# Gated cross-attention and routed expert block: eight staging places for expert weights, early zero rows, and one-tile-per-partition tables

## The chip, the cores and the metric

The kernel runs on one core of one Trainium2 chip. The metric is the device time of one execution in microseconds (us). Engines are called as the profile calls them: PE (TensorE matmuls; PEld its weight loads), DVE (VectorE), ACT (ScalarE), POOL (GpSimd) and SP (SyncE, which issues DMAs). A name with a q behind it (SPq, ACTq) is an engine's own sequencer, which runs register and DMA-issuing instructions.

## The reference

32 sequences of 112 tokens with 256 features pass through two residual blocks, all in float32:

```
x = x + tanh(g0) * relu( (relu(q k^T)/16 + mask) v )     q from layernorm(x), k and v from the context (375 rows)
h = layernorm(x)
a = 16-head softmax attention over h, followed by an output projection
p = softmax(a @ router_w + router_b); the two largest of 8, renormalised, are the token's weights
x = x + tanh(g1) * ( h + 0.3 * sum over the two experts of weight * (gelu(a @ w1[e] + b1[e]) @ w2[e] + b2[e]) )
```

The last sum is what matters here. Each of the 32 x 112 = 3584 tokens goes to two of eight experts, so 7168 rows have to be sorted by expert, multiplied by that expert's two matrices, and added back to their tokens.

## The kernel before

**Batches.** A software pipeline runs over the 32 batches (112 tokens each; every engine has its own copy of the loop, `pipeline`). It does both attentions and the routing. For each batch DVE adds the batch's counts to a running place per expert (`run`, L1232 and, for the last four batches, `last_place`, L1354), turns them into two destination rows per token (`slots`), and POOL scatters the token's 128 latent values, its weight and its token number (a row of 130 numbers, 520 bytes) to `rows_d` in HBM, two indirect DMAs per batch (L1592, and L1634 in `last_scatter`). Expert e owns the rows from e * CAP on. The last four batches are called W, X, Y and Z and are written out by hand behind the loop. Between their steps PE folds the output projection into the experts' first matrices (`weight_fold`, L809), ACT copies the results back (`folded`, L1064), and PE transposes the first bias (L879).

**Zero rows.** An expert's rows are worked in tiles of 128, so the last tile of each expert must be filled up with zero rows. When the last batch is placed, DVE writes the eight end places to `zidx` (L1451). SP writes 128 zero rows behind the ends of experts 0 to 3 (L460 to L462), ACT those of experts 4 to 7 (L1094 to L1097). Each value is read with a register load first. All eight raise `s_pad`.

**Tables.** DVE then works out, for all 63 possible tiles, which expert a tile belongs to and at which row of `rows_d` it starts (L1453 to L1488). Every one of the 128 partitions does the whole of it along the free dimension: the two largest steps are 63 tiles x 8 experts = 504 numbers wide. Partition 0's results become `table_e` and `table_r`, which all engines read with register loads. SP waits for both tables, for all scatters and for `s_pad` (L463 to L466) before it loads the first tile.

**Tiles.** `tile_pipeline` runs over NT = 63 tiles of 128 rows; PE works on three tiles at a time. For tile t:

- SP loads the 128 rows into one of XR = 8 places (`load_tile`, L480; the trace names the tile kpT, whose memory it uses). From the ninth tile on it first waits until the place's former tile, t - 8, has been transposed (`s_xtT`) and its output scatter has landed (`s_ysc`, L476 and L477).
- The expert's folded first matrix (128 x 512, 256 KB) is copied from SBUF to SBUF into one of WR = 4 staging places (`stage_expert`, L472; w<-w in the trace). ACT issues the copies of tiles 0 to 3 (L1104 to L1106), SP all later ones.
- PE transposes the rows (L906), DVE copies them (L1506), PE multiplies by the staged matrix (L899), ACT applies Gelu (L1117), PE multiplies by the second matrix (L912, for tile t - 1), DVE adds the bias and multiplies by the token's weight (L1510, L1515), and POOL scatters the 128 x 256 result to `y_d` (L1665).

**The order on SP.** One queue issues copies and row loads alternately, in this order (AHEAD = XR - WR = 4):

```
with sp.Fori(XR, NT // XR * XR - XR + 1, XR) as t:
    for k in range(XR):
        stage_expert(t + (k - AHEAD), k + AHEAD)
        load_tile(t + k, k)
```

So the copy of tile t - 4 stands directly in front of the row load of tile t, and behind the row load of tile t - 1. The code of a wait against a register that is made from an expression puts the arithmetic in front of the wait. `held` (L379 to L383) puts such a value into a register of its own, and the wait on `s_started`, which is always fulfilled by then, stands between.

**The end.** After the last scatter has landed SP reads `y_d` back in 16 pieces (L499), DVE adds them to the tokens (L1523, L1525), and ACT writes the output (L1124).

## Time and profile before

| what | value |
|---|---|
| median of 3 runs | 748.32 us (745.0 to 749.07) |
| the profiled execution's own time | 749.41 us |
| its span, from the first to the last instruction | 747.2 us |
| instructions | 19886 |
| busy: PE, PEld | 664.2 us (89%), 581.3 us (78%) |
| busy: DVE, ACT, POOL | 479.1, 410.4, 378.7 us |
| mean granted TensorE clock | 0.969 of full speed |
| moved by DMA | 71.65 MB, 96 GB/s on average |

The profiled execution is one run of the program with the hardware profiler on. Its own time stands 1.1 us above the median of the three. The span leaves out what lies before the first and behind the last instruction (2.2 us here). In the listings the first column is the start in us from the beginning of the span and the second the duration in us. Matmul ends are modelled, and in fp32 each matmul is two instructions in the trace, so "x8" under L899 is four matmuls of one tile.

### The profile page before, as it was taken

The page shows a single profiled execution, that of the slowest core. Times are in us where ns is not written, and L with a number is a line of the kernel's source. Part 1 is how long each engine was busy: PE and PEld are TensorE (multiplying, and loading weights), DVE is VectorE, ACT ScalarE, POOL GpSimd, SP SyncE. Part 2 cuts the span into 40 slices and gives each one's busy share as a digit, 9 for nine tenths or more (in the row PEclk, how much of TensorE's full clock was granted, in tenths as well). Part 3 has the DMA queues.
Part 4 walks back from the last instruction along what each step waited for, and adds up shares of the span by engine and source line. Part 5 has one row for each costly group of instructions (what it writes and reads, how often), then busy time and mean ns, then how long its engine had stood idle before and what let it go on. Part 6 is the DMA issues. An engine that isn't in the chain of part 4 may idle for free.

```text
span 747.2 us, 19886 instructions
## 1 busy us (share of the span) xinstructions
PE 664.2 (89%) x5701; PEld 581.3 (78%) x5702; DVE 479.1 (64%) x1551; ACT 410.4 (55%) x1029; POOL 378.7 (51%) x583
## 2 busy tenths in 40 slices
PE   1999999999999999999999998878999999999800
PEld 1889989989988988988988997437778788778700
DVE  4258888888888888888888887852333333333356
ACT  2367777777777776776777775533333333333300
POOL 2356677667677676676676675521323333333300
PEclk9999999999999999999999999997999999999955
DMA  6346511111111111111111100023443443444299
GB/s 180 119 162 222 176 43 60 33 39 60 33 39 60 33 39 60 33 39 60 33 39 56 37 16 11 11 61 116 147 152 134 146 140 135 141 143 150 90 273 317
DMA packets 50884, 71.65 MB, mean 96 GB/s; under 512 B 7588, under 2 KB 29986, under 8 KB 50722
## 3 DMA queue, kind: packets, MB, share of 16 engines
q1 hardware_dynamic: 32626, 44.55, 18.6%
q10 hardware_dynamic: 13152, 15.62, 6.4%
q0 software_dynamic: 5072, 11.08, 4.5%
q8 instruction: 16, 0.26, 0.1%
q14 instruction: 18, 0.15, 0.1%
HBM read 39.43 MB, written 16.19 MB: 74 GB/s over the span
## 4 chain that ended last, share of the span: by engine, by line
PE 75%; DMA 12%; issue 4%; SPq 3%; DVE 3%; ACT 1%; ACTq 1%; POOL 1%; POOLq 0%; DVEq 0%
PE pa L554 10%; PE sc L912 8%; PE sc L624 6%; PE pm L660 6%; PE pm L691 5%; PE pa L899 5%; PE pm L514 5%; DMA w<-w 4%; PE pm L668 4%; DMA y_d<-vp,kpT 4%; DMA pT<-y_d 4%; PE pa L708 4%; PE sc L531 3%; PE pa L599 3%; PE pa L597 3%
## 5 line engine op out<-in xcount | busy, mean ns | idle before, releaser
L1117 ACT ACTIVATE pT<-pa,b1T 128x128 f32<-128x128 f32 x252 | 71.8, 368 | 130.0 <-PE pa L899 130.0
L1665 POOL DMA_INDIRECT y_d<-vp,kpT x63 | 61.6, 978 | 150.1 <-DVE vp L1515 145.2
L912 PE MATMUL sc<-w,pT 128*128 x504 | 123.1, 388 | 1.4 <-issue 0.9
L912 PEld LDWEIGHTS sc<-w,pT 128*128 128x128 f32 x504 | 91.3, 191 | 16.8 <-issue 4.6
L1510 DVE TENSOR_TENSOR vp<-sc,b 128x256 f32<-128x256 f32 x63 | 26.8, 425 | 103.7 <-PE sc L912 103.7
L899 PEld LDWEIGHTS pa<-pT,w 128*128 128x128 f32 x504 | 64.6, 196 | 24.2 <-issue 19.5
L899 PE MATMUL pa<-pT,w 128*128 128x128 f32 x504 | 71.1, 285 | 10.1 <-DMA w<-w 8.5
L1601 POOL TENSOR_SCALAR kx_lo<-k_lo,con 128x112 fp32r<-128x112 f32 x124 | 68.2, 563 | 8.3 <-DVE k_lo L1276 7.1
L1592 POOL DMA_INDIRECT rows_d<-row,slots x56 | 55.6, 992 | 29.8 <-issue 24.9
L1196 DVE TENSOR_TENSOR pT<-sc,mx 112x896 f32<-112x896 f32 x60 | 65.5, 1092 | 2.9
L1189 DVE TENSOR_REDUCE mx<-sc 112x8 f32<-112x896 f32 x60 | 64.9, 1082 | 0.5
L1565 POOL TENSOR_TENSOR ctx_lo<-ctx_in,ctx_hi 128x750 fp32r<-128x750 f32 x32 | 53.1, 1659 | 19.8 <-ACT ctx_hi L948 14.8
L624 PE MATMUL sc<-con,pT 112*112 112x112 f32 x480 | 55.9, 259 | 0.0
L599 PE MATMUL pa<-wv_hi,ctx_lo 128*125 128x256 f32 x192 | 54.3, 283 | 0.0
L597 PE MATMUL pa<-wv_hi,ctx_hi 128*125 128x256 f32 x192 | 54.1, 282 | 0.0
L598 PE MATMUL pa<-wv_lo,ctx_hi 128*125 128x256 f32 x192 | 54.0, 281 | 0.0
L660 PE MATMUL pm<-qpT,kpT 128*125 128x112 f32 x384 | 49.3, 278 | 0.8 <-ACT qpT L974 0.8
L624 PEld LDWEIGHTS sc<-con,pT 112*112 112x112 f32 x480 | 49.0, 134 | 0.1
L691 PE MATMUL pm<-vp,lgT 125*112 125x256 f32 x192 | 46.8, 380 | 0.4 <-DVE lgT L1249 0.4
L660 PEld LDWEIGHTS pm<-qpT,kpT 128*125 128x125 f32 x384 | 44.5, 189 | 0.9 <-ACT qpT L974 0.9
L1014 ACT ACTIVATE kx_hi<-k_hi,con 128x112 fp32r<-128x112 f32 x124 | 37.7, 385 | 0.0
L554 PE MATMUL pa<-ctx_hi,wk_hi 128*128 128x376 f32 x128 | 36.2, 365 | 0.5 <-issue 0.5
(269 smaller groups left out, 1634.8 us busy)
## 6 DMA issues: line engine op xcount, KB each, us to landing
w<-w SPq DMA_DIRECT2D x59, 256.0 KB
ctx_in<-in_ctx SPq DMA_DIRECT2D x32, 375.0 KB, 3.1
w<-in_w ACTq DMA_DIRECT2D x4, 2048.0 KB, 10.5
kpT<-rows_d SPq DMA_DIRECT2D x63, 65.0 KB, 1.9
xs<-in_x SPq DMA_DIRECT2D x32, 112.0 KB, 2.0
pT<-y_d SPq DMA_DIRECT2D x8, 448.0 KB, 6.1
out<-xb ACTq DMA_DIRECT2D x16, 224.0 KB, 6.1
vp<-y_d SPq DMA_DIRECT2D x4, 448.0 KB, 6.0
```

The lines of the kernel that those rows point to most:

```text
L554: last = mm(pa[:, m, 0:S2E], w[:, d, m * 128:(m + 1) * 128], x[:, u(0), d, :], start=start and d == 0, stop=stop and d == DC - 1)
L597: mm(o, ctx_hi[:, u(0), d, c * KP:(c + 1) * KP], wv_hi[:, d, :], start=False, stop=False)
L599: return mm(o, ctx_lo[:, u(0), d, c * KP:(c + 1) * KP], wv_hi[:, d, :], start=False, stop=d == DC - 1)
L624: last = nc.tensor.transpose(sc4[0:S, 2 * half_ + h // SH, (h % SH) * S:(h % SH + 1) * S], probs[:, 8 * half_ + h, :], ident[0:S, 0:S])
L660: last = mm(pm[1][0:KP, c * S:(c + 1) * S], kpT[:, u(0), d, c * KP:(c + 1) * KP], qpT[:, u(0), d, :], start=d == 0, stop=d == DC - 1)
L691: last = mm(pm[1][0:S, 0:D], lgT[:, u(0), c, :], vp[:, u(0), c, :], start=c == 0, stop=c == KC - 1)
L899: last = mm(pa[:, v, f * TILE:(f + 1) * TILE], w1s[:, k, f * 128:(f + 1) * 128], xtT[:, v, :], start=True, stop=True)
L912: last = mm(pt[:, v1, 0:D], hT[:, v1, f, :], w2[:, bass.ds(e, 1), f, :].rearrange("p o f -> p (o f)"), start=f == 0, stop=f == FC - 1)
L1117: last = a(hT[:, v, f, :], pa[:, v, f * TILE:(f + 1) * TILE], ACT.Gelu, bias=b1T[:, bass.ds(e, 1), f:f + 1].rearrange("p o f -> p (o f)"))
L1189: v.tensor_reduce(mx[:, u(2), 8 * half_:8 * half_ + 8], sc4[0:S, g, 0:SH * S].rearrange("p g (j t) -> p g j t", j=SH), AX.X, ALU.max).then ...
L1196: return v.tensor_tensor(probs[:, 8 * half_:8 * half_ + 8, :].rearrange("p (g j) t -> p g j t", g=2), sc4[0:S, g, 0:SH * S].rearrange("p g ...
L1601: last = g.tensor_scalar(kx_lo[:, j, :], k_lo[:], con[:, C_SELQ + j:C_SELQ + j + 1], None, ALU.mult)
```

## The change

WR grows from 4 to 8, so there are as many staging places as row places. SP issues the copy of tile t and then the row load of tile t; ACT issues the copies of tiles 0 to 3, SP those of 4 to 7 among its first loads. Their waits take their values through `held`. `zidx` is taken after batch W; SP alone writes the zero rows, 512 behind each expert's place at that time, in eight DMAs, and POOL waits for them before it scatters batch X. CAP grows by 128 rows for that. The tables are worked out with tile p on partition p (8 numbers wide), two matmuls turn them into rows of partition 0, and DVE copies these out of PSUM.

```diff
 FC = F // 128
 T = B * S
 TILE = 128
-CAP = T + TILE
+CAP = T + 2 * TILE
 NT = (2 * T + E * (TILE - 1)) // TILE
 ROW = LAT + 2
 C_W, C_DST = LAT, LAT + 1
 XR = 8
-WR = 4
+WR = 8
...
-        cnt_k = free2[:, 2 * NT * E:2 * NT * E + E * (T // TILE)].rearrange("p (e k) -> p e k", e=E)
+        part_k = sb("part_k", [128, E])
+        round_k = sb("round_k", [128, E])
+        step_e = sb("step_e", [128, E])
         ntile = sb("ntile", [128, E])
         ends = sb("ends", [128, E])
-        ge = free2[:, 0:NT * E].rearrange("p (t e) -> p t e", e=E)
-        gc = free2[:, NT * E:2 * NT * E].rearrange("p (t e) -> p t e", e=E)
-        scratch = lambda k: free2[:, (2 * NT + T // TILE) * E + k * NT:(2 * NT + T // TILE) * E + (k + 1) * NT]
-        tile_s, tile_v, tile_k, tile_ev = scratch(0), scratch(1), scratch(2), scratch(3)
-        tile_e = sb("tile_e", [128, NT])
-        tile_er = sb("tile_er", [128, NT])
-        tile_r = sb("tile_r", [128, NT])
-        tile_rv = sb("tile_rv", [128, NT])
+        ge = sb("ge", [128, E])
+        gc = sb("gc", [128, E])
+        tile_s = sb("tile_s", [128, 1])
+        tile_v = sb("tile_v", [128, 1])
+        tile_e = sb("tile_e", [128, 1])
+        tile_r = sb("tile_r", [128, 1])
+        tile_c = sb("tile_c", [128, 2])
...
             sp.wait_ge(s_zidx, 1)
-            for e in range(E // 2):
-                r = sp.value_load(zidx[0:1, e:e + 1], min_val=e * CAP, max_val=e * CAP + T)
-                nc.sync.dma_start(rows_d[bass.ds(r, TILE), :], zrow[:]).then_inc(s_pad, 16)
+            for e in range(E):
+                r = sp.value_load(zidx[0:1, e:e + 1], min_val=e * CAP, max_val=e * CAP + (B - 3) * S)
+                nc.sync.dma_start(rows_d[bass.ds(r, 4 * TILE), :].rearrange("(k p) n -> p k n", k=4),
+                                  zrow[:].unsqueeze(1).broadcast_to([128, 4, ROW])).then_inc(s_pad, 16)
             sp.wait_ge(s_table, 2)
...
-                sp.wait_ge(s_h1, t - WR + 1)
+                if not (isinstance(t, int) and t < WR):
+                    n0 = held(sp, t - WR + 1)
+                    sp.wait_ge(s_started, 1)
+                    sp.wait_ge(s_h1, n0)
                 nc.sync.dma_start(w1s[:, u % WR:u % WR + 1, :], w1f[:, bass.ds(e, 1), :]).then_inc(s_w1s[u % WR], 16)
 
             def load_tile(t, u):
                 if not (isinstance(t, int) and t < XR):
-                    sp.wait_ge(s_xtT, t - XR + 1)
-                    sp.wait_ge(s_ysc[u % 2], 8 * (t - XR - u % 2) + 16)
+                    n0 = held(sp, t - XR + 1)
+                    n1 = held(sp, 8 * (t - XR - u % 2) + 16)
+                    sp.wait_ge(s_started, 1)
+                    sp.wait_ge(s_xtT, n0)
+                    sp.wait_ge(s_ysc[u % 2], n1)
                 r = sp.value_load(table_r[0:1, t:t + 1] if isinstance(t, int) else table_r[0:1, bass.ds(t, 1)],
                                   min_val=0, max_val=(E - 1) * CAP + T)
                 nc.sync.dma_start(xt[:, u, :], rows_d[bass.ds(r, TILE), :]).then_inc(s_xt[u], 16)
 
-            AHEAD = XR - WR
             for k in range(XR):
+                if k == XR // 2:
+                    sp.wait_ge(s_w1f_sb, E)
                 load_tile(k, k)
+                if k >= XR // 2:
+                    stage_expert(k, k)
             with sp.Fori(XR, NT // XR * XR - XR + 1, XR) as t:
                 for k in range(XR):
-                    stage_expert(t + (k - AHEAD), k + AHEAD)
+                    stage_expert(t + k, k)
                     load_tile(t + k, k)
-            for t in range(NT // XR * XR, NT + AHEAD):
-                if t - AHEAD < NT:
-                    stage_expert(t - AHEAD, t - AHEAD)
-                if t < NT:
-                    load_tile(t, t % XR)
+            for t in range(NT // XR * XR, NT):
+                stage_expert(t, t % XR)
+                load_tile(t, t % XR)
...
+            pe.wait_ge(s_avT_sb, B)
+            pe.wait_ge(s_tev, 1)
+            mm(pa[0:1, 0, 0:128], tile_c[:, 0:1], ident, start=True, stop=True)
+            pe.wait_ge(s_trv, 1)
+            mm(pa[0:1, 0, 128:256], tile_c[:, 1:2], ident, start=True, stop=True).then_inc(s_turn, 1)
...
-            act.wait_ge(s_zidx, 1)
-            for e in range(E // 2, E):
-                r = act.value_load(zidx[0:1, e:e + 1], min_val=e * CAP, max_val=e * CAP + T)
-                nc.scalar.dma_start(rows_d[bass.ds(r, TILE), :], zrow[:]).then_inc(s_pad, 16)
             for e in (6, 7):
                 folded(e)
             a(warm[:], eps[:], ACT.Gelu)
 
             act.wait_ge(s_table, 2)
             act.wait_ge(s_w1f_sb, E)
-            for t in range(WR):
+            for t in range(XR // 2):
                 e = act.value_load(table_e[0:1, t:t + 1], min_val=0, max_val=E - 1)
                 nc.scalar.dma_start(w1s[:, t:t + 1, :], w1f[:, bass.ds(e, 1), :]).then_inc(s_w1s[t], 16)
...
             last_place(W)
+            dve.wait_ge(s_run, W + 1)
+            v.tensor_copy(zidx[:], run[0:1, W % 2, :]).then_inc(s_zidx, 1)
             last_logits(X)
...
             end = run[:, (B - 1) % 2, :]
+            big = float(2 ** 23)
+            P = con[:, C_P:C_P + 1]
             dve.wait_ge(s_run, B)
-            v.tensor_copy(zidx[:], end[0:1, :]).then_inc(s_zidx, 1)
-
             v.tensor_tensor(cnt[:], end, con[:, C_BASE:C_BASE + E], ALU.subtract).then_inc(s_cnt, 1)
             dve.wait_ge(s_cnt, 1)
-            v.tensor_tensor(cnt_k, cnt[:].unsqueeze(2).broadcast_to([128, E, T // TILE]),
-                                con[:, C_K:C_N].unsqueeze(1).broadcast_to([128, E, T // TILE]), ALU.is_gt).then_inc(s_cntk, 1)
+            v.tensor_scalar(part_k[:], cnt[:], 1.0 / TILE, 0.5 - 0.5 / TILE, ALU.mult, ALU.add).then_inc(s_cntk, 1)
             dve.wait_ge(s_cntk, 1)
-            v.tensor_reduce(ntile[:], cnt_k, AX.X, ALU.add).then_inc(s_ntile, 1)
+            v.tensor_scalar(round_k[:], part_k[:], big, None, ALU.add).then_inc(s_cntk, 1)
+            dve.wait_ge(s_cntk, 2)
+            v.tensor_scalar(ntile[:], round_k[:], -big, None, ALU.add).then_inc(s_ntile, 1)
             dve.wait_ge(s_ntile, 1)
             v.tensor_tensor_scan(ends[:], ones8[:], ntile[:], 0.0, ALU.mult, ALU.add).then_inc(s_ends, 1)
+            v.tensor_scalar(step_e[:], ntile[:], -float(TILE), float(CAP), ALU.mult, ALU.add).then_inc(s_tk, 1)
             dve.wait_ge(s_ends, 1)
-            J = con[:, C_J:C_J + NT]
-            ends_b = ends[:].unsqueeze(1).broadcast_to([128, NT, E])
-            v.tensor_tensor(ge, J.unsqueeze(2).broadcast_to([128, NT, E]), ends_b, ALU.is_ge).then_inc(s_ge, 1)
+            v.tensor_scalar(ge[:], ends[:], P, None, ALU.is_le).then_inc(s_ge, 1)
             dve.wait_ge(s_ge, 1)
-            v.tensor_reduce(tile_e[:], ge, AX.X, ALU.add).then_inc(s_te, 1)
-            v.tensor_tensor(gc, ge, ends_b, ALU.mult).then_inc(s_gc, 1)
-            dve.wait_ge(s_gc, 1)
-            v.tensor_reduce(tile_s, gc, AX.X, ALU.max).then_inc(s_ts, 1)
-
+            v.tensor_reduce(tile_e[:], ge[:], AX.X, ALU.add).then_inc(s_te, 1)
+            dve.wait_ge(s_tk, 1)
+            v.scalar_tensor_tensor(out=gc[:], in0=ge[:], scalar=1.0, in1=step_e[:], op0=ALU.mult, op1=ALU.mult,
+                                   accum_out=tile_s[:]).then_inc(s_ts, 1)
             dve.wait_ge(s_te, 1)
-            v.tensor_scalar(tile_v, tile_e[:], float(E) - 0.5, None, ALU.is_lt).then_inc(s_tv, 1)
+            v.tensor_scalar(tile_v[:], tile_e[:], float(E) - 0.5, None, ALU.is_lt).then_inc(s_tv, 1)
             dve.wait_ge(s_ts, 1)
-            v.tensor_tensor(tile_k, J, tile_s, ALU.subtract).then_inc(s_tk, 1)
+            v.scalar_tensor_tensor(out=tile_r[:], in0=P, scalar=float(TILE), in1=tile_s[:],
+                                   op0=ALU.mult, op1=ALU.add).then_inc(s_tr, 1)
             dve.wait_ge(s_tv, 1)
-            v.tensor_tensor(tile_ev, tile_e[:], tile_v, ALU.mult).then_inc(s_tev, 1)
-            dve.wait_ge(s_tk, 1)
-            dve.wait_ge(s_tev, 1)
-            v.tensor_scalar(tile_er[:], tile_e[:], float(CAP), None, ALU.mult).then_inc(s_ter, 1)
-            v.tensor_copy(table_e[:], tile_ev[0:1, :]).then_inc(s_table, 1)
-            dve.wait_ge(s_ter, 1)
-            v.scalar_tensor_tensor(out=tile_r[:], in0=tile_k, scalar=float(TILE), in1=tile_er[:],
-                                       op0=ALU.mult, op1=ALU.add).then_inc(s_tr, 1)
+            v.tensor_tensor(tile_c[:, 0:1], tile_e[:], tile_v[:], ALU.mult).then_inc(s_tev, 1)
             dve.wait_ge(s_tr, 1)
-            v.scalar_tensor_tensor(out=tile_rv[:], in0=tile_r[:], scalar=end[:, 0:1], in1=tile_v,
+            v.scalar_tensor_tensor(out=tile_c[:, 1:2], in0=tile_r[:], scalar=end[:, 0:1], in1=tile_v[:],
                                    op0=ALU.subtract, op1=ALU.mult).then_inc(s_trv, 1)
-            dve.wait_ge(s_trv, 1)
-            v.tensor_scalar(table_r[:], tile_rv[0:1, :], end[0:1, 0:1], None, ALU.add).then_inc(s_table, 1)
+            dve.wait_ge(s_turn, 1)
+            v.tensor_copy(table_e[:], pa[0:1, 0, 0:NT]).then_inc(s_table, 1)
+            v.tensor_scalar(table_r[:], pa[0:1, 0, 128:128 + NT], end[0:1, 0:1], None, ALU.add).then_inc(s_table, 1)
...
             last_scatter(W)
             last_row(Y)
+            pool.wait_ge(s_pad, 16 * E)
             last_scatter(X)
```

## Rows read from the trace of the kernel before

**Rows 1.** The page's first part: busy time, share of the span, and instructions.
```profile
PE 664.2 (89%) x5701; PEld 581.3 (78%) x5702; DVE 479.1 (64%) x1551; ACT 410.4 (55%) x1029; POOL 378.7 (51%) x583
```

**Rows 2.** Busy time by stretch; the last three columns are granted clock, DMA share, GB/s.
```profile
502.90:513.20 10.30, 6.21 (x23) 5.34 (x24) 0.88 (x3) 2.28 (x8) 0.00 (x0) 0.50 0.50 154
...
519.00:702.00 183.00, 172.61 (x990) 144.80 (x989) 61.98 (x174) 66.36 (x233) 56.97 (x59) 1.00 0.41 143
...
706.60:711.10 4.50, 0.00 (x0) 0.00 (x0) 0.98 (x2) 0.00 (x0) 1.95 (x2) 1.00 0.01 0
```

**Rows 3.** Timeline of PE: first matmuls of tiles 0, 2, 53, 54 and 62.
```profile
507.00 2.05 PE L899 MATMUL pa<-pT,w 128*128 128x128 f32 x8 [0.60 <-DVE pT L1506]
...
514.19 1.05 PE L899 MATMUL pa<-pT,w 128*128 128x128 f32 x8
...
676.04 1.05 PE L899 MATMUL pa<-pT,w 128*128 128x128 f32 x8
...
678.77 1.05 PE L899 MATMUL pa<-pT,w 128*128 128x128 f32 x8
...
702.05 1.05 PE L899 MATMUL pa<-pT,w 128*128 128x128 f32 x8
```

**Rows 4.** Waits from 535 to 690 us: total us, times, longest us.
```profile
PE pa L899 <- DMA w<-w: 7.6, 19, 0.7
```

**Rows 5.** The chain that ended last, one turn of it in the tile stage.
```profile
547.50 2.84 DMA y_d<-vp,kpT
...
552.45 0.05 SPq L472
...
552.55 2.98 DMA w<-w
```

**Rows 6.** Timeline of SP's DMA issues: two row loads with one copy between them.
```profile
671.90 0.35 SPq L480 DMA_DIRECT2D kpT<-rows_d  x1
...
674.43 0.35 SPq L480 DMA_DIRECT2D kpT<-rows_d  x1
```

**Rows 7.** The chain that ended last, between the last batch and the first tile.
```profile
499.57 2.90 DMA rows_d<-zrow
...
503.27 2.44 DMA kpT<-rows_d
...
505.96 0.46 PE pm L906
```

**Rows 8.** Timeline of DVE: placing of batch W, then the first, two inner and last table steps.
```profile
471.78 0.16 DVE L1354 TENSOR_TENSOR run<-pa,run 128x8 f32<-128x8 f32 x1
...
495.17 0.15 DVE L1453 TENSOR_TENSOR cnt<-run,con 128x8 f32<-128x8 f32 x1
...
496.20 0.17 DVE L1460 TENSOR_TENSOR_SCAN ends<-ones,ntile 128x8 f32<-128x8 f32 x1
496.41 0.68 DVE L1464 TENSOR_TENSOR vp<-con,ends 128x504 f32<-128x504 f32 x1
...
500.42 0.24 DVE L1488 TENSOR_SCALAR table_r<-tile_rv,run 1x63 int32<-1x63 f32 x1
```

**Rows 9.** Timelines of PE and ACT: bias transposes, and the last two folds.
```profile
497.86 1.04 PE L879 MATMUL sc<-con,b1r 128*128 128x128 f32 x8
...
499.94 1.09 ACT L1064 ACTIVATE w<-pm 128x512 f32<-128x512 f32 x2 [4.86 <-issue]
```

**Rows 10.** DMA issues: min, median, max ns of a large one, and the page's landing times.
```profile
L940 ACTq DMA_DIRECT2D w<-in_w x4: 374/390/410, 29.6 to 69.1; - x4
...
pT<-y_d SPq DMA_DIRECT2D x8, 448.0 KB, 6.1
```

**Rows 11.** Timeline of POOL: both scatters of batch X, the first of batch Z.
```profile
482.99 0.96 POOL L1634 DMA_INDIRECT rows_d<-row,slots  x1 [2.40 <-DVE slots L1361]
484.25 0.94 POOL L1634 DMA_INDIRECT rows_d<-row,slots  x1 [0.30 <-issue]
...
495.47 1.09 POOL L1634 DMA_INDIRECT rows_d<-row,slots  x1 [2.23 <-DVE slots L1361]
```

More of the change, by code:

```diff
@@ L352, in flamingo_block @@
         s_tv = sem("s_tv")
+        s_turn = sem("s_turn")
         s_tk = sem("s_tk")
```

## The prediction

> **What bounds the kernel now.** I read the page first. PE is busy for 89% of the span [rows 1], so whatever helps must either shorten PE's work or close its gaps. Busy time by stretch shows where gaps can be. The tile stage runs from about 507 to 706.6 us, and between 519 and 702 us PE is busy for 172.6 of 183.0 us, at the full granted clock [rows 2]. That seems to leave 10 us to win, but a busy PE is not a PE at its own pace, so I went to the timeline of PE and took the distance from one tile's first matmul to the next one's [rows 3]. From tile 2 (514.19) to tile 62 (702.05) it is 187.86 us for 60 tiles, 3.13 us each. From tile 53 to tile 54 it is 2.73 us, with copies and scatters under way as everywhere. Ten of the 57 distances from tile 5 on are 2.78 us or less, the rest up to 4.0 us.
>
> The waits name the holder: PE waits for the copy of the staged matrix, w<-w, 19 times between 535 and 690 us [rows 4]. The sum shown, 7.6 us, is less than the loss, because a PE that had to stop also issues its next weight loads and matmuls uncovered. The chain that ended last shows the ring [rows 5]: the output scatter of a tile goes out at 547.50 and has landed at 550.34; SP, which waited for it in front of a row load, issues that load and then the copy at 552.55; the copy has landed at 555.53, and PE starts on it. The copy waits for nothing but its place in SP's order: by the code it needs only that tile t - 4 left its staging place. It stands behind the row load of tile t + 3, and that one waits for the scatter of tile t - 5. So tile t starts when the scatter of tile t - 5 has landed, plus 5.2 us (550.34 to 555.53). Five tiles for one turn of the ring, at 3.13 us each, make a turn of 15.7 us; PE's pace needs only 13.7.
>
> Ahead of the tiles PE stands still from 498.9 [rows 9] to 505.96. The chain there is zero rows (issued 499.57, landed 502.47), then the first row load (issued 503.27), then PE's transpose at 505.96 [rows 7].
>
> **The change, part by part.**
>
> *Eight staging places.* The copy of tile t is now issued where that of tile t - 4 was, four tiles earlier: 4 x 2.73 = 10.9 us of air where it was about 2 us late. The row load keeps its place and its waits. In the same ring it needs: scatter of tile t - 8 landed, 1.1 us for SP to read the table and issue, 2.4 us to land [rows 7]. Scatters land some 10.4 us after their tile's first matmul (from the second-matrix matmuls two tiles later, then DVE, POOL and the 2.84 us of [rows 5]); with 3.5 us this is 13.9 us, against seven tiles and 0.9 us (20.0) until PE transposes it. It has 6 us. DVE's wait for an output place (scatter of tile t - 2, wanted at about 11.8, there at 10.4) has 1.4 us. So nothing else is late at 2.73, and the ten short distances show that PE, DVE, ACT and POOL can hold it. 60 x (3.13 - 2.73): 187.86 - 163.8 = **24.1 us less**.
>
> *SP's own pace.* This is what was cover and may lose it. With one copy and one load per tile SP needs at least 2.53 us (671.90 to 674.43) [rows 6], nearly PE's 2.73. The change adds three values put into registers and two waits on `s_started` per tile. The trace shows small queue instructions at 0.05 us plus 0.05 us to the next [rows 5]. Below, most of them replace arithmetic that is there now: 0.1 us (a gain I exclude, since a turn loses no instruction of its own). Above, five whole ones: 0.5 us. That gives 2.6 to about 3.1 us. I take 2.8. SP starts its eighth load when scatter 0 has landed, some 7 us before PE needs it, and can fall behind by that much over 54 tiles, 0.13 us each. Up to 2.86 us a tile it costs nothing; beyond, 54 x (pace - 2.73) - 7.
>
> *The first loads.* SP now alternates four loads with four loads and copies. At 1.2 to 1.3 us each, load and copy of tile 7 go out 14 us after the first load; PE wants them after about 20. Nothing.
>
> *Zero rows.* Four DMAs leave ACT, four leave SP's critical stretch, and eight larger ones go out on SP, which has nothing else to do then. Batch W is placed at 471.94 [rows 8]; `zidx` follows at 472.5. An issue does not grow with the pieces: 0.37 to 0.41 us for 2 MB [rows 10]. So eight times 1.11 us, the last at 481.5. One of 266 KB lands after between 2.9 us (65 KB, [rows 7]) and 6.1 us (448 KB, [rows 10]): 484.4 to 487.6; I take 485.3, near the first, as one follows another only every 1.1 us. POOL is the queue behind the new wait. Its scatter of batch X, 482.99 now [rows 11], moves to 485.3. Behind it stand the row of Z, which DVE wants by 494, and the scatters of Y and Z. Scatter X goes out in two DMAs 1.26 us apart [rows 11] and I give the second 2.8 us to land, as in [rows 5]: 4.1 us. The row of Z takes 0.6 us and scatter Y 2.5: all done by 492.5, and scatter Z comes at 495.47 [rows 11]. So the wait is free until the zero rows land at about 488.3. No loss, at the upper bound either.
>
> *Tables.* DVE needs 5.5 us from 495.17 to 500.66 now [rows 8]. A step on 8 numbers takes 0.21 us (496.20 to 496.41), one on 504 0.7 [rows 8]. Six small steps, then four with a scalar or a sum at an estimated 0.25 each: the second column is ready at about 497.3. But PE comes to the turning matmuls only behind the bias transposes, at 498.9 [rows 9]. Two fp32 matmuls with 128 columns (at 0.26 us each, as four of them take 1.05 in [rows 3]): 499.4. Two short copies on DVE: the tables stand at 499.8, 0.85 us earlier, not the 3 us that DVE alone would give.
>
> *The start of the tiles.* What ended the wait was not the tables but the zero rows (502.47). Next late are the tables: 499.8, then 0.2 for the semaphore and 0.8 for the table load and issue (502.47 to 503.27), so the row load goes out at 500.8, lands after 2.44, and PE starts at 503.5 instead of 505.96: **2.4 us less**. ACT, rid of four DMAs, does the last two folds [rows 9] at 498 instead of 499.94; its first copy goes out at 500.7 and is there for the first matmul at 504.6. Nothing.
>
> *PE's clock.* It is granted at half (1.2 GHz) from 502.9 to 513.2, during 6.2 us of PE work [rows 2]; PE had been idle since 498.9 [rows 9]. At the end PE is idle from 706.6, and the stretch up to 711.1 is still granted at full [rows 2]. So it fell after 4.0 and after 4.5 us of idleness. The new gap is 499.4 to 503.5, 4.1 us: on the edge. If it falls as before and stays low as long, more work lies in the slow stretch, since PE starts earlier: I take 0.9 us back, a gain of 1.5 at the start. The Trainium skill (TensorE: Matmul & The Clock Gate, Part 1) says that the monitor's window runs freely and is not reset by a kernel, so that the place of the transition varies from run to run. By that both outcomes could turn up in runs of one kernel.
>
> Sum against the profiled execution: 749.41 - 24.1 - 1.5 = 723.8 us. That execution stands 1.1 us above the median of the runs, 748.32, so I forecast **722.7 us**.
>
> **The rivals.**
>
> *The clock does not fall.* For it: the gap is 4.1 us, and the clock was still full 4.0 us into each of the two gaps that the trace has. Against it: it did fall within half a microsecond of that. Then tiles 0 to 2 take about 4.4 us (0.9 + 0.75 for the first turn of transpose, copy and matmul, then 2.73) instead of 7.19 (507.00 to 514.19), and the 0.9 us are not lost: 3.7 us less, **719 us**.
>
> *SP becomes the bound.* At 3.0 us a tile the formula gives 54 x 0.27 - 7 = 7.6 us: **730 us**. For it: 2.53 us now and added instructions. Against it: part of them replaces arithmetic, and the air at the start.
>
> *Something else keeps the pace.* If scatters land later when tiles come closer (143 GB/s now, 165 then), DVE's 1.4 us go first and a tile takes 2.9 us: 60 x 0.17 = 10 us, **733 us**. Against it: the short distances come in pairs with all transfers running.
>
> *Slower: SP at 3.4 us a tile.* Same place as above, with register loads that slow down (they vary), 54 x 0.67 - 7 = 29 us: **752 us**. The forecast's whole gain is gone at 3.3 us a tile, 0.8 above what SP needs now. Five instructions at 0.1 do not reach it.
>
> *The change doesn't do what it says*: the copy still waits for a scatter, since it stands behind the load of tile t - 1. That is true, but it is now the scatter of tile t - 9.
>
> **How the numbers follow.** Forecast 0.45, clock stays up 0.30, SP at about 3.0 us 0.12, another pace-holder 0.09, slower 0.02, nothing gained 0.02. The range must take in the first three: 717 us (719 with 2 us of spread; the three runs span 4 us) to 731. About 3.7 us (0.5%) is what a measurement of this kernel can tell from no change. Faster by more: 0.96; within: 0.02; slower by more: 0.02.
>
> **What would show it.** In the tile stage: distances of 2.73 to 2.8 us throughout, no wait of PE for w<-w, SP waiting for scatters in nearly every turn. If SP is the bound, its issues are evenly 2.8 to 3.0 us apart, without a wait, and late tiles wait for kpT<-rows_d. At the start: PE's first transpose near 503.5, table_r from DVE near 499.8, zero rows landed near 485, POOL's scatter X right behind. The granted clock of the stretch from 503 to 513 tells the first rival. The forecast is wrong if distances stay at 3 us or more, or if the first transpose comes after 505.

## The result and the profile after

The changed kernel takes **720.31 us** (median of 4 runs, 719.63 to 721.74) against 748.23 us for the kernel before beside it (4 runs, 745.0 to 749.07). The ratio is 0.9635, with a 95% interval of 0.9616 to 0.9655. 722.7 us (717 to 731) was forecast. The profiled execution took 720.33 us, with a span of 718.2 against 747.2, so **29.0 us** are to be found.

The page. PE's share of the span and of the chain that ended last has grown, and the DMA share of the chain, 12% before, is 4%. (First the chain's shares before; then, for the changed kernel, busy us, share and instructions by engine, and the chain's shares.)

```profile
PE 75%; DMA 12%; issue 4%; SPq 3%; DVE 3%; ACT 1%; ACTq 1%; POOL 1%; POOLq 0%; DVEq 0%
...
PE 652.2 (91%) x5705; PEld 584.0 (81%) x5706; DVE 478.2 (67%) x1551; ACT 411.2 (57%) x1029; POOL 378.5 (53%) x583
...
PE 90%; DMA 4%; DVE 2%; issue 1%; ACT 1%; ACTq 1%; POOL 1%; SPq 0%; POOLq 0%; DVEq 0%
```

**The tile stage.** The timeline of PE (start, duration, engine, line). L914 is the first matrix's matmul, L899 in [rows 3]. The first two lines are tiles 2 and 3, the next two tiles 45 and 46 and their work between, then two tiles in the region where distances vary, and last tile 62:

```profile
509.95 1.05 PE L914 MATMUL pa<-pT,w 128*128 128x128 f32 x8
512.68 1.05 PE L914 MATMUL pa<-pT,w 128*128 128x128 f32 x8
...
627.31 1.05 PE L914 MATMUL pa<-pT,w 128*128 128x128 f32 x8
628.20 0.27 PE L921 MATMUL pm<-con,kpT 128*128 128x128 f32 x1
628.62 1.99 PE L927 MATMUL sc<-w,pT 128*128 x8
630.45 1.05 PE L914 MATMUL pa<-pT,w 128*128 128x128 f32 x8
...
647.27 1.05 PE L914 MATMUL pa<-pT,w 128*128 128x128 f32 x8
650.29 1.05 PE L914 MATMUL pa<-pT,w 128*128 128x128 f32 x8
...
675.04 1.05 PE L914 MATMUL pa<-pT,w 128*128 128x128 f32 x8
```

From tile 2 (509.95) to tile 62 (675.04) it is 165.09 us instead of 187.86: **22.8 us less**, 2.75 us a tile. Up to tile 45 every distance is 2.73 us (as 509.95 to 512.68); between tiles 45 and 56 six are longer, 2.81 to 3.14 us (627.31 to 630.45, 647.27 to 650.29). At 2.73 throughout it would be 163.8, so 1.3 us were lost there.

The waits of the stretch from 505 to 676 us (us in total, times, longest). No row of it names w<-w, which stood there 19 times before [rows 4]. What PE still waits for has no releaser in the profile:

```profile
PEld sc L927 <- issue: 0.8, 3, 0.4
PEld pa L914 <- issue: 0.8, 1, 0.8
...
PE pa L914 <- issue: 0.4, 1, 0.4
```

SP's queue has no wait for a scatter, here or in any turn. Copy and row load go out by turns, a pair in 2.73 us here (642.66 to 645.39); from tile 16 to tile 56 a pair takes 2.85 us on average, worked out from the starts of the row loads (before: 3.18). Seven of eight pairs take 2.80 us on average. Every eighth, in which SP's loop over eight tiles comes round (its branch is L497), takes 3.2 to 3.5 us (628.06 to 631.29):

```profile
628.06 0.34 SPq L489 DMA_DIRECT2D kpT<-rows_d  x1
...
631.29 0.34 SPq L489 DMA_DIRECT2D kpT<-rows_d  x1
...
642.66 0.35 SPq L489 DMA_DIRECT2D kpT<-rows_d  x1
643.94 0.52 SPq L478 DMA_DIRECT2D w<-w  x1
645.39 0.34 SPq L489 DMA_DIRECT2D kpT<-rows_d  x1
```

**The start.** The chain there (start, duration, what), which [rows 7] showed for before. The tables end the wait, no longer the zero rows:

```profile
498.53 0.21 DVE table_e L1494
498.74 0.20 DVE table_r L1495
...
499.69 1.78 DMA kpT<-rows_d
...
501.70 0.31 PE pm L921
```

The first row load goes out at 499.69 (503.27 before) and PE's first transpose is at 501.70 (505.96). The timelines of DVE and PE confirm who is late for the tables. DVE has its column at 496.18 and waits 2.35 us, since PE comes to the two turning matmuls only behind the bias transposes (L889):

```profile
495.96 0.22 DVE L1491 SCALAR_TENSOR_TENSOR tile_c<-tile_r,run,tile_v 128x1 f32<-128x1 f32 x1
...
498.53 0.21 DVE L1494 CAST table_e<-pa 1x63 int32<-1x63 f32 x1 [2.35 <-PE pa L895]
```

```profile
496.93 1.04 PE L889 MATMUL sc<-con,b1r 128*128 128x128 f32 x8
497.90 0.38 PE L893 MATMUL pa<-con,tile_c 128*1 128x128 f32 x2
498.12 0.38 PE L895 MATMUL pa<-con,tile_c 128*1 128x128 f32 x2
501.70 0.30 PE L921 MATMUL pm<-con,kpT 128*128 128x128 f32 x1 [3.21 <-DMA kpT<-rows_d]
```

POOL's timeline: the scatter of batch X stood 5.24 us behind the zero rows, that of Z comes at 494.55 and waits for its own slots, as before ([rows 11]: 495.47):

```profile
486.48 0.95 POOL L1641 DMA_INDIRECT rows_d<-row,slots  x1 [5.24 <-DMA rows_d<-zrow]
...
494.55 0.94 POOL L1641 DMA_INDIRECT rows_d<-row,slots  x1 [1.27 <-DVE slots L1372]
```

Busy time by stretch (stretch, its length, PE, PEld, DVE, ACT, POOL busy, granted clock, DMA share, GB/s), as in [rows 2]. The clock is at half for 6.8 us instead of 10.2:

```profile
498.50:502.30 3.80, 0.30 (x1) 0.14 (x1) 0.59 (x4) 0.73 (x2) 0.00 (x0) 1.00 0.33 104
502.30:509.10 6.80, 6.07 (x23) 5.37 (x24) 0.78 (x3) 2.29 (x8) 0.00 (x0) 0.50 0.57 193
512.00:630.00 118.00, 117.85 (x733) 108.71 (x733) 45.97 (x129) 49.55 (x174) 42.71 (x44) 1.00 0.47 161
```

Tile 2 starts at 509.95 instead of 514.19, 4.2 us earlier. Batch Z was placed at 493.69 instead of 494.61, so 0.9 of them belong to the batches and **3.3** to the start. From tile 62 to the end of the span it takes 43.1 us instead of 45.1: 2.0. So the 29.0 us are 22.8 (tiles) + 3.3 (start) + 0.9 (batches) + 2.0 (end).

### The profile page after: what moved, and what is told of

It reads as the page before. It is cut to its first block, busy times and chain, and to the rows that moved or that the text cites. A ratio compares the mean times of both kernels' runs of the same rounds, so it can differ in the third digit from the quotient of the medians.

```text
span 718.2 us, 19983 instructions
## 1 busy us (share of the span) xinstructions
PE 652.2 (91%) x5705; PEld 584.0 (81%) x5706; DVE 478.2 (67%) x1551; ACT 411.2 (57%) x1029; POOL 378.5 (53%) x583
## 4 chain that ended last, share of the span: by engine, by line
PE 90%; DMA 4%; DVE 2%; issue 1%; ACT 1%; ACTq 1%; POOL 1%; SPq 0%; POOLq 0%; DVEq 0%
PE sc L927 15%; PE pa L564 10%; PE pa L914 8%; PE sc L634 6%; PE pm L670 6%; PE pm L701 6%; PE pm L524 5%; PE pm L678 4%; PE pa L718 4%; PE sc L541 4%; DMA pT<-y_d 3%; PE pa L609 3%; PE pa L607 3%; PE pa L608 3%; PE pm L680 2%; PE pa L606 2%
## 5 line engine op out<-in xcount | busy, mean ns | idle before, releaser
L927 PE MATMUL sc<-w,pT 128*128 x504 | 120.5, 383 | 0.2
L927 PEld LDWEIGHTS sc<-w,pT 128*128 128x128 f32 x504 | 91.6, 192 | 11.2 <-issue 0.8
L914 PEld LDWEIGHTS pa<-pT,w 128*128 128x128 f32 x504 | 67.6, 196 | 4.7 <-issue 0.8
L914 PE MATMUL pa<-pT,w 128*128 128x128 f32 x504 | 68.4, 280 | 1.0 <-DVE pT L1513 0.6
```

The costliest lines, as they stand in the source:

```text
L914: last = mm(pa[:, v, f * TILE:(f + 1) * TILE], w1s[:, k, f * 128:(f + 1) * 128], xtT[:, v, :], start=True, stop=True)
L927: last = mm(pt[:, v1, 0:D], hT[:, v1, f, :], w2[:, bass.ds(e, 1), f, :].rearrange("p o f -> p (o f)"), start=f == 0, stop=f == FC - 1)
```

## The experiments

Two theories on the tile stage. The first: before, the copy was late for its place in SP's order alone, and eight places mend that. The second, formed when the first traces were in: after the change SP's own pace, 2.85 us for a copy and a row load, holds PE from about tile 45 on. It went like this: SP starts some 8 us ahead, loses 0.12 us to PE with every tile, and the time from the issue of a row load to its transpose on PE shrinks from 8.3 us (tile 8) to 5.0 (tile 31) and 2.8 (tile 46). There PE's distances begin to grow, and in this kernel it does not go below 2.7. The rivals: DMA traffic or scatters hold the late tiles, or PE's own weight loads.

In the summaries below T2 and T62 are the starts of the first matmul of tiles 2 and 62, and "air" is the shortest time from a row load's issue to its transpose, from tile 8 on. The ratios are to the kernel before in the same group of runs. Its medians were 749.59 us in the first group of kernels (`staging_only`, `start_only`, `four_places_earlier`, `clock_filler`) and 748.84 us in the other two, so across groups the ratios compare better than the times.

### One part of the change at a time

**staging_only**: the kernel before with the eight places, the new order on SP and the waits through `held` that belong to them; zero rows, tables and CAP stay.

```diff
-WR = 4
+WR = 8
...
-                    stage_expert(t + (k - AHEAD), k + AHEAD)
+                    stage_expert(t + k, k)
                     load_tile(t + k, k)
```

> The kernel before with the eight staging places and the new order on SP alone; zero rows and tables as before. Theory 1 (the copy's place in SP's order made the tiles wait): tiles from 3 to 62 at 2.75 us each, so about 22.8 us less than before, near 725.5 us; the first transpose stays 7 us behind the last matmul of the batches. Rival (part of the 28 us gained came from the earlier zero rows and tables through other ways than the start, or the end of the kernel got shorter by the larger CAP): clearly above 726.

Measured: 725.85 us (724.56 to 726.73), ratio 0.9671 (0.9640 to 0.9702). The timeline of PE, tiles 0, 2 and 62:

```profile
506.25 2.04 PE L906 MATMUL pa<-pT,w 128*128 128x128 f32 x8 [0.59 <-DVE pT L1513]
...
513.47 1.05 PE L906 MATMUL pa<-pT,w 128*128 128x128 f32 x8
...
679.72 1.05 PE L906 MATMUL pa<-pT,w 128*128 128x128 f32 x8
```

T2 to T62 is 166.25 us: 21.6 of the 22.8 us of the tile stage are here. The start's gain is not: tile 0 comes at 506.25 (before 507.00), and 0.7 us of that difference is batch Z, placed earlier in this execution. Air 2.5 us, SP's pair 2.87 us: the bound of SP is here too.

**start_only**: the changed kernel with four places and with the order and the waits on SP of before.

```diff
-WR = 8
+WR = 4
...
-                    stage_expert(t + k, k)
+                    stage_expert(t + (k - AHEAD), k + AHEAD)
```

> The changed kernel with four staging places and SP's old order; early zero rows and new tables stay. Theory 1: tiles at 3.13 us again, and only the earlier start is left, 3.3 us by the trace of the changed kernel: 744 to 746 us. If the 2 us that the end of the kernel lost come from the moved HBM addresses (CAP), it is 742 to 744. Rival (the start gains more once it is alone, because the ring of scatters begins earlier): below 742.

Measured: 744.32 us (743.67 to 746.39), ratio 0.9926 (0.9901 to 0.9951). T2 509.82 as in the changed kernel, T2 to T62 191.06 us (3.18 a tile), and the wait of before is back (waits of 505 to 700 us):

```profile
PE pa L907 <- DMA w<-w: 13.5, 20, 2.3
```

By its ratio the start is worth 5.5 us where the tile stage has its old ring (3.7 to 7.4 by the interval). The profiled execution, the slowest of the five, has a span only 2.9 us shorter than before, since its tile stage took 3.2 us longer. With both parts the ratios multiplied would give 0.9671 x 0.9926 = 0.9599, and the changed kernel has 0.9635: about 2.7 us of the two gains would be missing when both are in. The intervals leave room for none, so this shows no loss. Its sign is what the second theory says: tiles that start earlier find SP no further ahead.

**four_places_earlier**: the kernel before, with four places and every copy issued one row load earlier, that of tile t in front of the row load of tile t + 3 instead of t + 4. The copy's own wait goes through `held`, as in the changed kernel.

```diff
-            AHEAD = XR - WR
+            AHEAD = XR - WR - 1
...
+            stage_expert(WR, WR)
...
-                    stage_expert(t + (k - AHEAD), k + AHEAD)
+                    stage_expert(t + (k - AHEAD), (k + XR - AHEAD) % XR)
```

> The kernel before with its four staging places, but each copy is issued one row load earlier, so tile t waits for the scatter of tile t - 6 instead of t - 5. Theory 1 (the ring scatter, load, copy, PE sets the distance): one turn takes 15.7 us and now holds six tiles, 2.62 us each, less than PE's 2.73; so PE's pace holds nearly everywhere: 725 to 729 us. Rival (the number of places counts, since a copy can't start before its place is free): less than 8 us gained, 740 us or more.

Measured: 726.98 us (726.43 to 729.15), ratio 0.9699 (0.9667 to 0.9732). Row loads are never late (air 7.6 us). Of PE's 19 waits for w<-w [rows 4] one is left (waits of 505 to 680 us):

```profile
PE pa L902 <- DMA w<-w: 1.1, 1, 1.1
```

A tile takes 2.82 us, with SP's pair at 2.85. The copy is still what comes last, issued 2.6 to 3.3 us before its tile's first matmul from tile 23 to tile 59, but SP's pace sets it now and no scatter. So the number of places was not the shortage. The order was, and four places in the better order bring nearly all of the gain. The first theory is shown from both sides.

**cap_only**: the kernel before with 128 more rows between experts in `rows_d`, since the end (T62 to the end of the span) had become 2.0 us shorter for no reason that the change gives.

```diff
-CAP = T + TILE
+CAP = T + 2 * TILE
```

> The kernel before with CAP = T + 2 * TILE and nothing else. Theory A (the end of the kernel is 2 us shorter in the changed one because the larger CAP moves y_d in HBM): the stretch from tile 62 to the end is 43.1 to 43.4 us instead of 45.1, and the time is 1 to 2 us below before. Rival B (it varies by itself from run to run): 44 to 45.5 us, and the time is as before within 1 us.

Measured: 748.38 us (10 runs, 746.7 to 751.62), ratio 1.0006 (0.9985 to 1.0027). Its end took 44.3 us. By its interval the time lies between 1.1 us below before and 2.0 above, and the end is not the 43.1 to 43.4 us that CAP would have given. Over the twelve executions here, one of each kernel, the end takes 43.1 to 45.1 us. So no effect of CAP shows, and 1 to 2 us of end and batches between two single executions can't be given to an edit.

### The start: zero rows, tables, clock

**late_zero_rows**: the changed kernel with the zero rows where they were before: from the final counts, four on SP and four on ACT, and no wait on POOL.

```diff
-            dve.wait_ge(s_run, W + 1)
-            v.tensor_copy(zidx[:], run[0:1, W % 2, :]).then_inc(s_zidx, 1)
...
+            v.tensor_copy(zidx[:], end[0:1, :]).then_inc(s_zidx, 1)
...
-            pool.wait_ge(s_pad, 16 * E)
```

> The changed kernel with its new tables, but the zero rows written as before: 128 per expert, from the last batch's places, four by SP and four by ACT, no wait on POOL. Theory 1 (the zero rows' landing at 502.5 us set the start in the kernel before, and the tables come free without them): the first row load goes out 2.6 us later than in the changed kernel; with a part of the longer half-clock stretch 2.6 to 3.5 us above it, 723 to 724 us. Rival (the zero rows were hidden behind the tables): within 1 us of the changed kernel.

Measured: 725.21 us (724.65 to 725.61), ratio 0.9677 (0.9656 to 0.9699). The tables stand at 498.22, but the chain goes through the zero rows again:

```profile
497.94 2.91 DMA rows_d<-zrow
...
501.66 2.39 DMA kpT<-rows_d
```

From the placing of Z to the first row load it takes 8.69 us, in the changed kernel 6.00: **2.7 us for the zero rows** alone. The time stands 4.9 us above 720.31 (3.1 by the ratios), more than the 2.7, and above the 723 to 724 expected. In the profiled executions 4.8 us part the spans: T2 comes 2.4 us later (although batch Z was placed 0.7 us earlier), the tile stage takes 1.3 us longer, with distances growing from tile 38 on instead of 45, and the end 1.2. PE's first transpose came after a gap of 6.5 us instead of 3.2, and the clock was at half for 10.2 us (500.8 to 511.1), but T0 to T2 took no longer for it: 6.96 us, 7.35 in the changed kernel.

**old_tables**: the changed kernel with the tables of before, worked out 504 numbers wide on DVE, without the two turning matmuls.

```diff
-            mm(pa[0:1, 0, 0:128], tile_c[:, 0:1], ident, start=True, stop=True)
-            mm(pa[0:1, 0, 128:256], tile_c[:, 1:2], ident, start=True, stop=True).then_inc(s_turn, 1)
```

> The changed kernel with the old tables (63 tiles along the free dimension on DVE, no turning matmuls). Theory 1 (the new tables save only what lies behind PE's bias transposes): table_r is ready 0.8 us later than in the changed kernel, and so is everything after it: about 0.8 us above it, near 721 us. Rival (the 3 us that DVE alone saves count): 2.5 us or more above the changed kernel.

Measured: 720.75 us (719.25 to 722.05), ratio 0.9618 (0.9591 to 0.9644). By time this tells nothing from the changed kernel. By the trace `table_r` is done 5.99 us after Z is placed, in the changed kernel 5.24, and the first row load goes out 6.78 against 6.00 us behind it: 0.8 us for the tables, as the prediction had it, and a part of the whole that can't be measured by time.

**clock_filler**: the changed kernel with three more fp32 matmuls of 512 columns behind PE's last matmul of the batches, so that PE's gap shrinks.

```diff
+            pe.wait_ge(s_w1f_sb, 6)
+            for _ in range(3):
+                mm(sc4[:, 2, :], ident, b1r[:, 0, :], start=True, stop=True)
```

> The changed kernel with three extra fp32 matmuls of 512 columns on PE (0.86 us each) right behind the turning matmuls, into a free part of PSUM; nothing reads them. Theory 1 (the half clock from 502.3 to 509.1 us comes from PE's idle 3.2 us): the clock stays at full, tiles 0 to 2 take 4.4 us instead of 7.3, so 2.9 us less, near 717.5 us. Rival (the clock falls anyway, or the start is bound by something else): 720 us or more.

Measured: 721.0 us (720.21 to 721.3), ratio 0.9608 (0.9579 to 0.9636). The clock does not fall. PE's timeline, and the same stretch as above:

```profile
498.34 2.84 PE L898 MATMUL sc<-b1r,con 128*128 128x512 f32 x6
501.94 0.30 PE L924 MATMUL pm<-con,kpT 128*128 128x128 f32 x1 [0.76 <-DMA kpT<-rows_d]
...
507.84 1.05 PE L917 MATMUL pa<-pT,w 128*128 128x128 f32 x8
```

```profile
502.30:509.10 6.80, 5.57 (x37) 4.92 (x38) 1.42 (x5) 2.28 (x9) 0.00 (x0) 1.00 0.61 199
```

T2 comes at 507.84 instead of 509.95, 2.1 us earlier, and T62 at 675.89 instead of 675.04, so nothing is left of it. A tile takes 2.80 us instead of 2.75, and the time from a row load's issue to its transpose is down to 2.8 us from about tile 26 instead of 46. The clock did what was expected, the time did not: 717.5 us was expected and 721.0 came. A gain at the start is swallowed by SP, as the second theory says.

### SP's pace

**act_copies**: the changed kernel with the copies off SP. ACT issues that of tile t + 7 behind its Gelus of tile t; SP has row loads alone.

```diff
                 for k in range(XR):
-                    stage_expert(t + k, k)
                     load_tile(t + k, k)
...
+                    if not isinstance(t, int) or t + XR - 1 < NT:
+                        n = t + XR - 1
...
+                        nc.scalar.dma_start(w1s[:, c:c + 1, :], w1f[:, bass.ds(e, 1), :]).then_inc(s_w1s[c], 16)
```

> The changed kernel with the copies of tile 7 and later issued by ACT, seven tiles ahead behind its four Gelus, so SP issues only row loads in the tile stage. Theory 2 (SP, at 2.85 us a tile against PE's 2.73, is the bound from about tile 45 on): distances of 2.73 us up to tile 62, 1.3 us less than the changed kernel, near 719 us, and no row load issued less than 5 us before its transpose. Rival (the late distances of 2.8 to 3.1 us come from PE's own register loads): the same distances appear in the last third, and the time stays near 720.3 us; or ACT becomes late: above 721 us.

Measured: **718.62 us** (718.4 to 720.06), ratio 0.9594 (0.9570 to 0.9617). Every distance is 2.73 us, in the region too where the changed kernel has 3 us:

```profile
642.05 1.05 PE L912 MATMUL pa<-pT,w 128*128 128x128 f32 x8
...
644.78 1.05 PE L912 MATMUL pa<-pT,w 128*128 128x128 f32 x8
```

The air is 6.8 us at its least, and T2 to T62 takes 163.75 us, which is 60 x 2.73. With the same bytes moved and PE's program as it was, traffic and PE's own weight and register loads are out as the cause. SP, with row loads alone, is now ahead and waits for the scatters of the tiles before in nearly every turn (SP's waits, 512 to 672 us):

```profile
SPq L486 <- DMA y_d<-vp,kpT: 72.2, 53, 2.9
```

The issue costs ACT nothing that PE feels (ACT is idle 1.59 us in front of each tile's Gelus):

```profile
640.52 1.14 ACT L1126 ACTIVATE pT<-pa,b1T 128x128 f32<-128x128 f32 x4 [1.59 <-PE pa L912]
641.57 0.53 ACTq L1134 DMA_DIRECT2D w<-w  x1
```

It is the fastest version of this study together with the next one. Beside `old_tables`, which ran in the same group, it is 2.1 us faster; beside the changed kernel 1.7 by the medians and 3.1 by the ratios, whose intervals just touch. By the trace 1.3 us of it are the tile stage; 0.7 more lie between the placing of Z and T2.

**sp_extra_load**: the changed kernel with one more register load per tile on SP, behind the row load; its value isn't used.

```diff
+                sp.value_load(table_e[0:1, t:t + 1] if isinstance(t, int) else table_e[0:1, bass.ds(t, 1)],
+                              min_val=0, max_val=E - 1)
```

> The changed kernel with one more register load (and its range check) on SP per tile; its value is not used. Theory 2 (SP's queue is the bound late in the stage): such a load with its register work takes 0.5 to 0.55 us, SP needs about 3.4 us a tile instead of 2.85, its air of 5.6 us is used up after some ten tiles, and then PE goes at SP's pace: 54 x (3.4 - 2.73) - 5.6 - 1.3 = 29 us more than the changed kernel, near 749 us. Rival (SP has air through the whole stage): the load is hidden for the most part, below 728 us.

Measured: 756.46 us (754.56 to 758.49), ratio 1.0092 (1.0060 to 1.0124): **36 us more** from one added load a tile, and 0.9% slower than before. T2 to T62 takes 201.16 us, 36.1 more. SP's pair takes 3.43 us instead of 2.85, the air is used up by tile 9, and from there a tile of PE takes what SP takes. That is 7 us above the 749 expected: the added load stands in SP's first eight turns too, so a row load of tile 8 goes out only 3.0 us before its transpose (8.3 in the changed kernel), and there was no air of 5.6 us to take off. In the timeline of SP a pair is 3.47 us (604.55 to 608.02). PE's waits from 560 to 700 us name the row load for a small part, the issue for the rest:

```profile
604.55 0.35 SPq L489 DMA_DIRECT2D kpT<-rows_d  x1
...
608.02 0.35 SPq L489 DMA_DIRECT2D kpT<-rows_d  x1
```

```profile
PEld sc L929 <- issue: 22.8, 39, 0.8
PE sc L929 <- issue: 12.0, 35, 0.6
...
PEld pm L923 <- DMA kpT<-rows_d: 2.6, 4, 0.8
PE pm L923 <- DMA kpT<-rows_d: 1.9, 4, 0.6
```

The reason for the label "issue" is where the wait stands. In PE's program the wait for a row load has the transpose behind it, then a register load and the second matrix's matmuls (L927 in the changed kernel, L929 here). One late row (issued at 604.55):

```profile
606.48 0.33 PE L923 MATMUL pm<-con,kpT 128*128 128x128 f32 x1 [0.23 <-DMA kpT<-rows_d]
607.43 1.99 PE L929 MATMUL sc<-w,pT 128*128 x8 [0.62 <-issue]
```

The transpose runs as soon as the row has landed, 1.9 us after its issue. The second matrix's matmuls start 0.95 us behind it, where in the changed kernel they start 0.11 us behind it when the row was early enough (645.36 and 645.47; in front of tile 46, above, it is 0.42, 628.20 and 628.62). So most of what a late row costs stands at L929, as issue. How early a row has to be is read from the changed kernel: its distances begin to grow when 2.8 us are left from issue to transpose, some 0.8 us more than the 1.9 to 2.0 that a landing takes. That the register load behind the wait is these 0.8 us was not tested by an edit.

**act_copies_filler**: both edits together, to see whether the clock's 2 us come out once SP is not the bound.

> Both edits: the copies from tile 7 on issued by ACT, and the three extra matmuls of 512 columns behind the turning matmuls (their result is not read). Theory 2 (clock_filler gained 2.1 us at the start and lost it to SP's pace, which ended at the same time as without it): with SP out of the way the gain stays: distances of 2.73 us throughout, 2.1 us below act_copies, near 716.5 us. Rival (the earlier start is lost elsewhere, for example to ACT, which now issues copies while the first tiles come closer): 718 us or more.

Measured: 718.72 us (6 runs, 717.37 to 721.6), ratio 0.9589 (0.9561 to 0.9618). The clock did not fall and T0 to T2 took 5.12 us (6.44 in `act_copies`). From the tables to T62 it is 172.67 us, in `act_copies` 174.09, so the trace has 1.4 us of gain. The time does not show it: the batches ahead of Z took 1.2 us longer in this execution, and the runs spread over 4 us. Inconclusive by time, and the miss of 2 us against the expectation stays open.

## Why the prediction was right, and where its steps were off

The sum was right, 722.7 for 720.3, and its two parts were the right ones. That it came so near is in part luck: the tile stage gained 1.3 us less than forecast and the start 1.8 us more, and the two misses nearly cancel.

- **The ring** was read rightly. `staging_only` has nearly the whole gain of the tile stage alone and `start_only` none; `four_places_earlier` shows that the copy waited for its place in SP's order and for no memory. 24.1 us were forecast, 22.8 came. The floor of 2.73 us a tile holds up to tile 45.
- **SP's own pace** is the step whose 1.3 us are missing. The pace was taken at 2.8 us, which is what seven of eight pairs take; the eighth, with the turn of the loop, takes 3.2 to 3.5, and the average is 2.85. No term of the sum stood for that turn. The statement that up to 2.86 us costs nothing was wrong: it counted 7 us of air as if a row could land at the moment of its transpose. PE's distances grow as soon as 2.8 us are left from issue to transpose, landing included, so of the 8.3 us at tile 8 only some 5.5 can be lost. They are gone at tile 46.
- **"SP waiting for scatters in nearly every turn"** was wrong. SP has no such wait in the tile stage. The same prediction took a pace for SP that is slower than PE's, and such an SP has no time to wait in; in `act_copies`, where SP is the quicker one, it has 53 of these waits. The sign given for an SP bound (late tiles wait for kpT<-rows_d, issues evenly apart) was a poor one: the changed kernel shows no such wait and `sp_extra_load` a few, most of the delay is shown as an issue of the matmuls behind, and SP's issues come at 2.85 us only on average.
- **Zero rows**: a last landing at 485.3 was forecast, free until 488.3. POOL's scatter X went at 486.48, and scatter Z lost nothing. `late_zero_rows` puts 2.7 us on this part.
- **Tables**: 0.85 us were forecast, behind PE's bias transposes and not DVE's 3 us. Against the placing of Z it is 0.81 in the profile, and 0.8 against `old_tables`.
- **The start** was mis-sized, 1.5 for 3.3. 0.9 was taken back for the clock, with a half stretch as long as before; it was 6.8 us instead of 10.2, and T0 to T2 took only 0.2 us longer (7.35 against 7.18). And the first row load landed after 1.78 us, not 2.44, which no part of the change is shown to give.
- **The clock**: it fell 3.8 us after PE's last matmul (498.50 to 502.30), earlier than the 4.0 and 4.5 that the trace of before had, with a gap of 3.2 us and not the 4.1 forecast. The rival in which it stays up did not come about by itself; `clock_filler` made it, and shows that it would not have changed the time: 719 us was worked out for it without SP's bound, which eats the 2 us. The Trainium skill (TensorE: Matmul & The Clock Gate, Part 1) says that the place of the transition varies with the monitor's own, free-running window. The traces here agree with a varying place: at the start of the tiles the clock fell between 2.2 us (`act_copies`) and 4.2 us (`four_places_earlier`) after PE's last matmul. So "on the edge" at a gap of 4.1 us was read too finely from two cases: in all ten kernels with a gap of 3.2 us or more it fell, and in the two with 0.6 and 0.8 us it did not. The half stretch was 6.8 us in the six kernels with gaps of 3.2 to 6.2 us, and 10.2 us in the four with 6.5 to 7.6; the kernels differ in more than the gap, and no edit was made for this alone.
- **The rival "slower"** (SP at 3.4 us a tile, 752 us) is what `sp_extra_load` built: at 3.43 us it took 756.5. Its mechanism and place were right, its price 4 us too low, since the 7 us of air were too many again (hardly any was left there).
- 2.9 us of the profiled difference (batches 0.9, end 2.0) belong to no step. Such parts differ by 1 to 2 us between executions of every kernel here.

## What to carry to other kernels

When a transfer is late, look at what stands in front of it in its queue before buying it a buffer: here one place earlier in the order, with the old four buffers, gave nearly what eight buffers gave. Then compare the queue's own pace with the engine's, over a whole turn of its loop with the branch; a lead at the start hides a slower queue for dozens of rounds, and once it is used up every gain made ahead of the loop disappears in it. Split such a queue over an engine that idles at that point, and count a load as due when the waiting engine's queue reaches the wait, not when the data is used.

## What was not expected of the hardware

- One register load more per tile cost SP 0.58 us a tile (2.85 to 3.43), though the record of the load itself lasts 0.27 us in the median. Its line leaves two more records on SP's queue each time, 0.15 and 0.02 us (register work and the range check, L490 of `sp_extra_load`); what is left of the 0.58 are the steps from one record to the next.
- The landing of the first 65 KB row load took 1.78 us in the changed kernel and 2.39 to 2.44 in `late_zero_rows` and before [rows 7], where zero rows had just been written. These writes do not explain it: it took 1.78 us in `four_places_earlier` and 1.91 in `cap_only`, which write them as late, and 2.52 in `sp_extra_load`, which writes them early.
